# A shared expert computed in pieces inside the rounds of a capacity search, with its down projection's tokens on the partitions

## The edit

The shared expert's last two steps, its products, its down projection and its addition to `x` all move from behind the index lists into the rounds of the search.

- On PE each of rounds 0 to 3 gets one up matmul behind its count (step 2 gate, step 2 up, step 3 gate, step 3 up), and each of rounds 4 to 7 two token tiles of the down projection.
- The down projection swaps its operands: the hidden tile is the stationary one and the weights stream, so the result has the tokens on the partitions, as `x` has. The zeroed sums, the closing matmuls, the copy to `yT` and the transposes back are left out for this FFN.
- On DVE rounds 0, 1, 4 and 5 get one product each, and rounds 8 and 9 one addition to `x` each, behind the flags and ahead of the wait for the count.
- ACT does all four Gelus ahead of the experts; `hh` keeps the four products in slots of their own.
- `x_shared` is raised twice, by the two additions, and SP waits for both before it stores `x`; PE no longer waits for it.

```diff
-            sp.wait_ge(S("x_shared"), 1)
+            sp.wait_ge(S("x_shared"), 2)
...
                     mm.then_inc(S("counted"), 1)
+                    if layer == 1:
+                        shared1_beside(i)
...
-                pe.wait_ge(S("f_yT"), 2 * (layer + 1))
+                pe.wait_ge(S("f_yT"), layer + 2)
...
             def shared1():
-                return gated_steps(1, [(m, n, P) for n in range(2) for m in range(2)], 0, lambda m: sh1_sb[:, m, :],
-                                   lambda m: sh1_sb[:, 2 + m, :], lambda m: sh1_sb[:, 4 + m, :], xnT, False)
+
+                def up(s, which):
+                    m, n = s % 2, s // 2
+                    if s >= 2:
+                        pe.wait_ge(S("sg1") if which == 0 else S("h1"), s - 1)
+                    mm = pe.matmul(bank[2 * m + which][:, :], sh1_sb[:, 2 * which + m, :], xnT[:, n * 512:(n + 1) * 512], start=True, stop=True)
+                    if which == 1:
+                        mm.then_inc(S("gu1"), 1)
+
+                def down(t):
+                    pe.wait_ge(S("h1"), 2 * (t // 4) + 2)
+                    for m in range(2):
+                        mm = pe.matmul(bank[6 + t // 4][:, (t % 4) * P:(t % 4 + 1) * P],
+                                       hh[:, 2 * (t // 4) + m, (t % 4) * P:(t % 4 + 1) * P], sh1_sb[:, 4 + m, :],
+                                       start=(m == 0), stop=(m == 1), skip_group_check=True)
+                    if t % 4 == 3:
+                        mm.then_inc(S("down1"), 1)
+                return up, down
...
+            def shared1_beside(i):
+                up, down = shared1()
+                if i < 4:
+                    up(2 + i // 2, i % 2)
+                elif i < 8:
+                    down(2 * i - 8)
+                    down(2 * i - 7)
...
-                open_sums()
-                down(0)
-                up(2)
-                down(1)
-                up(3)
-                down(2)
-                down(3)
-                close_sums(1)
-                add_out(1)
-
...
-                pe.wait_ge(S("x_shared"), 1)
                 up_x(0)
...
+                def gelu1(s):
+                    act.wait_ge(S("gu1"), s + 1)
+                    if s >= 2:
+                        act.wait_ge(S("h1"), s - 1)
+                    act.activation(sg[:, s % 2, :], bank[2 * (s % 2)][:, :], ACT.Gelu).then_inc(S("sg1"), 1)
+
...
+            def shared1_beside(i):
+                if i in (0, 1, 4, 5):
+                    s = i if i < 2 else i - 2
+                    dve.wait_ge(S("sg1"), s + 1)
+                    dve.tensor_tensor(hh[:, s, :], bank[2 * (s % 2) + 1][:, :], sg[:, s % 2, :], ALU.mult).then_inc(S("h1"), 1)
+                elif i >= 8:
+                    c = i - 8
+                    dve.wait_ge(S("down1"), c + 1)
+                    dve.tensor_tensor(x[:, 4 * c:4 * c + 4, :], bank[6 + c][:, :].rearrange("p (t d) -> p t d", t=4),
+                                      x[:, 4 * c:4 * c + 4, :], ALU.add).then_inc(S("x_shared"), 1)
...
                                       ALU.is_ge).then_inc(S("compared"), 1)
+                    if layer == 1:
+                        shared1_beside(i)
                     dve.wait_ge(S("counted"), DIGITS * layer + i + 1)
```

More of the change, by code:

```diff
@@ L954, in shared1_first @@
                 pe.wait_ge(S("sh_in"), 32)
-                up(0)
-                up(1)
+                for s in range(2):
+                    up(s, 0)
+                    up(s, 1)
+            def shared1_beside(i):
[5 more added lines that the diff above has]
+                    down(2 * i - 7)
             def experts1():
-                up, down = shared1()
                 out = bank[5][:, 0:256]
@@ L1225, in experts1 @@
             def experts1():
+                def gelu1(s):
[3 more added lines that the diff above has]
+                    act.activation(sg[:, s % 2, :], bank[2 * (s % 2)][:, :], ACT.Gelu).then_inc(S("sg1"), 1)
                 for s in range(4):
-                    gated(1, ACT.Gelu, s, s, P)
-                add_out(1)
+                    gelu1(s)
                 def turned_in(e):
@@ L1293, in add_out @@
                 for c in range(2):
-                    act.wait_ge(S("f_sum"), 2 * (layer + 1))
+                    act.wait_ge(S("f_sum"), layer + 2)
                     copy(yT[:, c, :], bank[6 + c][:, :]).then_inc(S("f_yT"), 1)
@@ L1677, in experts1 @@
             def experts1():
-                for s in range(4):
-                    product(1, s, s, P)
-                add_out(1)
-                dve.sem_inc(S("x_shared"), 1)
                 def hidden(e):
@@ L1730, in add_out @@
                 for c in range(2):
-                    dve.wait_ge(S("f_out"), 2 * layer + c + 1)
+                    dve.wait_ge(S("f_out"), layer + c + 1)
                     ins = dve.tensor_tensor(x[:, 4 * c:4 * c + 4, :], bank[c][:, :].rearrange("p (t d) -> p t d", t=4),
@@ L1736, in _ @@
             for name in ("at_lg", "at_xn", "at_xT", "at_xTc", "at_p", "at_res", "at_on", "at_ot", "at_otc",
-                         "gates_used0", "h1", "h2", "down1", "down2"):
+                         "gates_used0", "h2", "down2"):
                 dve.sem_inc(S(name), CREDIT)
```

## What the kernel has to compute

```python
def _L1_ffn_ref(hidden_states, gate_w, Wg, Wu, Wd, Sg, Su, Sd):
    E, F_C, D = 16, 2.0, 128
    ...
    C = int(T * F_C / E)                                  # 128 tokens for each expert
    scores = softmax(flat_x @ gate_w.T).T
    topk_weight, topk_idx = top_k(scores, C)              # each expert chooses its tokens
    xg = flat_x[topk_idx]
    h = gelu(einsum('ecd,eid->eci', xg, Wg)) * einsum('ecd,eid->eci', xg, Wu)
    eo = einsum('eci,edi->ecd', h, Wd) * topk_weight[..., None]
    out = zeros.at[topk_idx].add(eo)
    shared = (gelu(hidden_states @ Sg.T) * (hidden_states @ Su.T)) @ Sd.T
    return out + shared                                   # Sg, Su: 256 x 128, Sd: 128 x 256
```

## Baseline

| | |
|---|---|
| runs | 847.59, 830.51, 836.44 us; median 836.44 |
| profiled execution | 840.18 us, of which the span from first to last instruction is 838.2 |
| busy share of the span | PE 70%, PEld 41%, DVE 34%, ACT 25%, POOL 17% |
| mean granted TensorE clock | 0.808 of 2.4 GHz |
| the chain that ended last, by engine | PE 54%, DVE 15%, POOL 10%, issue 8%, DMA 7%, ACT 6% |
| search of the second FFN | from about 380 to 411 us |
| ranks and index lists | to about 427 us |
| rest of the shared expert | about 427 to 441 us |
| loop over the experts | about 441 to 521 us |

### Its profile

How to read it: one execution, slowest core, us unless ns; L and a number is a source line. 1 busy time by engine, 2 the same in 40 slices (tenths; PEclk the granted TensorE clock), 3 DMA queues, 4 the chain that set the end, 5 groups by cost and what they waited for, 6 DMA issues and landing times.

```text
span 838.2 us, 7744 instructions
## 1 busy us (share of the span) xinstructions
PE 584.9 (70%) x2461; PEld 342.3 (41%) x2461; DVE 287.7 (34%) x730; ACT 208.7 (25%) x411; POOL 145.5 (17%) x152
## 2 busy tenths in 40 slices
PE   2788532899996587964277775385899777853585
PEld 1356421344443255642234443242433354542364
DVE  3465453100012233335632221245444306643021
ACT  1323100233333132311012332220211243320242
POOL 7200100000002200000033554100000262223132
PEclk9987655899999587766579998565799899975598
DMA  7300001132313000000004672000000301001300
GB/s 252 102 1 0 1 0 26 41 86 76 74 50 151 1 0 1 0 26 3 0 15 130 199 209 52 25 1 0 1 28 29 133 20 61 0 1 38 112 17 8
DMA packets 30322, 41.26 MB, mean 49 GB/s; under 512 B 5377, under 2 KB 25029, under 8 KB 30162
## 3 DMA queue, kind: packets, MB, share of 16 engines
q1 hardware_dynamic: 26610, 37.03, 13.9%
q0 software_dynamic: 3680, 3.82, 2.5%
HBM read 35.06 MB, written 6.24 MB: 49 GB/s over the span
## 4 chain that ended last, share of the span: by engine, by line
PE 54%; DVE 15%; POOL 10%; issue 8%; DMA 7%; ACT 6%; POOLq 0%; DVEq 0%; ACTq 0%
PE bank L835 7%; PE bank L841 7%; PE bank L610 6%; PE bank L639 3%; DMA xgr<-rows,idx 3%; DMA residual<-eo,idx 2%; PE bank L624 2%; PE bank L866 2%; DVE ind L1621 2%; PE bank L870 2%; POOL pr L494 2%; PE bank L756 2%; PE bank L719 2%; PE bank L772 2%; PE bank L862 2%
## 5 line engine op out<-in xcount | busy, mean ns | idle before, releaser
L835 PE MATMUL bank<-lg,wbig 128*128 128x512 f32 x128 | 65.1, 613 | 10.7 <-DVE lg L1652 10.7
L1223 ACT ACTIVATE PT<-bank 128x512 f32<-128x512 f32 x64 | 38.2, 597 | 111.4 <-PE bank L835 111.4
L841 PE MATMUL bank<-PT,wbig 128*128 128x512 f32 x128 | 62.8, 592 | 0.0
L1065 ACT ACTIVATE PT<-bank 128x512 f32<-128x512 f32 x64 | 36.1, 596 | 101.0 <-PE bank L624 81.0
L428 POOL TENSOR_TENSOR rstd<-ve,neghalf 128x8 f32<-128x8 f32 x8 | 13.2, 1647 | 228.7 <-DVE ve L1332 228.4
L1652 DVE TENSOR_TENSOR lg<-xnT,gb 128x1024 f32<-128x1024 f32 x8 | 9.8, 1226 | 96.7 <-DMA gb<-gates 96.7
L610 PE MATMUL bank<-A,xaT 128*128 128x512 f32 (+1 forms) x64 | 37.7, 718 | 7.5 <-ACT xaT L1065 7.5
L835 PEld LDWEIGHTS bank<-lg,wbig 128*128 128x128 f32 x128 | 25.1, 197 | 42.8 <-issue 42.8
L772 PE MATMUL bank<-ind,ones_bf 128*128 128x56 bf16 (+1 forms) x160 | 13.7, 250 | 38.5 <-DVE ind L1621 38.5
L624 PE MATMUL bank<-ident,pr 128*128 128x128 f32 x192 | 30.2, 309 | 10.0 <-POOL pr L494 7.4
L841 PEld LDWEIGHTS bank<-PT,wbig 128*128 128x128 f32 x128 | 24.5, 191 | 30.9 <-issue 30.9
(11 more groups left out here) (310 smaller groups left out, 1089.9 us busy)
## 6 DMA issues: line engine op xcount, KB each, us to landing
wbig<-in_fw SPq DMA_DIRECT2D x16, 768.0 KB, 5.2
wbig<-in_fw SPq DMA_DIRECT2D x8, 544.0 KB, 5.4
wbig<-in_fw SPq DMA_DIRECT2D x8, 512.0 KB, 3.4
gb<-gates SPq DMA_DIRECT2D x8, 512.0 KB, 8.8
wbig<-in_aw SPq DMA_DIRECT2D x1, 2048.0 KB, 9.4
sorted_rows<-rowpad SPq DMA_DIRECT2D x1, 1950.0 KB, 15.6
Vb<-sorted_rows SPq DMA_DIRECT2D x3, 650.0 KB, 5.8
wbig<-in_fw SPq DMA_DIRECT2D x8, 192.0 KB, 2.3
```

Source lines behind the costliest of these rows:

```text
L835: pe.matmul(bank[s % 4][:, :], wring[:, j, m * P:(m + 1) * P], xg[:, j, n * 512:(n + 1) * 512], start=True, stop=True).then_inc(S("gu0"), 1)
L841: mm = pe.matmul(bank[6 + n][:, :], wring[:, j, 512 + m * P:512 + (m + 1) * P], hh[:, s % 4, :], start=False, stop=False, skip_group_check ...
L1065: return act.activation(dst, src, ACT.Copy)
L1223: act.activation(hh[:, s % 4, :], bank[s % 4][:, :], ACT.Relu).then_inc(S("h0"), 1)
```

## Forecast, written ahead of the run

Bound: the chain of waits from the index matmul through the shared expert to the first expert's up projection. Terms −9.05 + 0.2 − 2.2 + 1.7 = −9.35 us gave 827 on a median of 836.44; range 818 to 836.

## Timing with the edit

Faster: a run takes 1.1% less time than it did.

The median went from 842.13 us (19 runs, 830.51 to 847.59) to 829.49 (19 runs, 823.11 to 842.6). Nine of the 19 runs before and five of the 19 after lay more than 1.5% above the fastest of their kernel and are left out of the ratio; over the others it is **0.9894, with a 95% interval from 0.9859 to 0.9929**: faster by 8.9 us, between 5.9 and 11.8. A second series, with its own runs of the kernel before, gave 0.9926 [0.9886, 0.9965].

What follows compares the result with a forecast made beforehand.

Steps and rivals of the forecast that it cites:

- The tail: Index matmul to first expert's up projection: it starts at 431.9 in place of 440.95, 9.05 us earlier.
- the 4 that were named as a sign of being wrong: Behind the index lists: the prediction is wrong if PE's first transpose waits more than 4 us for the gather.
- The first rival: Ahead of the expert loop: first gather lands late, at 5.5 us; −6.85 us, or 829.6; chance 0.12.
- Pieces on PE: Search rounds 0 to 7: matmuls hidden at the higher clock, 0 us; at the lower, 1.2 us at most.
- Pieces on DVE: Six search rounds: a product or addition costs 0.04 each, +0.2 us; 4.2 if no part were hidden.
- The second rival: Search: pieces don't hide, clock falls, rounds keep 3.06 us, four are stretched; −5.95 us, or 830.5; chance 0.10.
- Clock in the search: Search rounds: higher clock kept, counts of six rounds take 0.36 less each, −2.2 us; bounds 0 and −2.5.
- Cold start: Expert loop's start: PE at the lower clock after idling, between nothing and 3.5 us more; middle taken, +1.7 us.
- The third rival: Expert loop runs cold, PE paces it; with six cold experts the kernel is 6.4 us slower, 843; chance 0.08.
- The fourth: Rival: expert loop also gets shorter, scatters closer together; −13.4 us, or 823, 819 in its strong form; chance 0.10.
- wait for `eo` beyond the first three: Expert loop: the prediction is wrong if scatters beyond the first three wait for `eo`; no size given.
- The sum: Whole kernel: −9.05 + 0.2 − 2.2 + 1.7 = −9.35 us, 827 on the median of 836.44.

## Afterwards

### Why the prediction was right, point by point

**The tail, −9.05:** G fell by 9.42 and 9.26. The path was the one named. The first gather landed in 2.73, between the bound of 2.5 and the 3.0 taken, and the transpose at the lower clock took 0.48. PE's first transpose waited 3.89 us for it, just under the 4 that were named as a sign of being wrong. The first rival (a late gather) did not occur.

**Pieces on PE, 0:** right, and the room was larger than I thought. I had priced an up matmul at 1.02 by its duration against a gap of 2.13. By starts it occupies 0.92, and a second fits. The 1.2 us for pieces that stick out at the lower clock did not show: around 403 four matmuls took 2.03 in place of 2.44, and PE still waited 0.30 for the flags behind them.

**Pieces on DVE, +0.2:** in rounds with counts of 0.57 the cost was 0, and a useless one cost nothing either. The second rival fell with that, although one of its conditions came true for a while: around 403 the clock was down for some 3 us.

**Clock in the search, −2.2:** with the DVE term the sum was −2.0, and R fell by 2.00. The match to the hundredth is luck: all seven slow counts became faster (−2.5, the bound), the dip gave 0.5 back, and the DVE pieces cost nothing. That the clock is the cause, and not some other effect of the pieces, is shown by the kernel without them (42.90, counts of 0.93) and by the one with useless matmuls (40.36).

**Cold start, +1.7:** this term was mis-sized. S rose by 0.29. The clock was back within 4 us of the first up projection, nearly as soon as before, so that the lower bound held and not the middle that I took. The loop before had begun cold itself, and only the difference counts: a warm start has S = 8.2 (the new form at the old place, and both kernels with filled waits), a short cold one 9.7 to 10.0. The row from 441 to 444 that I quoted for the lower bound said just that. A longer cold start does occur, though not one that costs 3.5 more than before: in the kernel without pieces and in the one with one DVE piece more S was 11.7, 1.9 above before. Against a warm start a cold one costs 1.5 to 1.8 us when short and 3.5 when long, and the kernel before already paid 1.5.

The rule weighed there (the Trainium skill, "TensorE: Matmul & The Clock Gate", section "HAM oscillation — how this bites in real kernels") says that a tile behind a wait for a transfer begins at half the clock, and advises a loop in which PE stays warm, at the full clock. This case agrees where the wait was left empty (3.89 us, and the first up projection at 0.50) and where it was filled to its end (1.00, and S of 8.2). With 2.19 us of it left empty the up projection began at 1.00, the clock fell within it, and S was 10.78: work in a part of the wait gained nothing.

**The third rival**, a loop that runs cold and a slower kernel, did not occur: PE's clock was 0.92 from 435 to 438. **The fourth**, a shorter loop, did not either; L was 70.4 and 73.7 and lies in the spread of before or above. Scatters did wait for `eo` beyond the first three (the sixth, seventh and tenth), which was named as a sign of being wrong. It is none: in the first trace of the kernel before the sixth, ninth, eleventh and fifteenth do so too.

**The sum:** R, G and S together gave −11.1 where the terms made −9.35, the difference being the cold start (1.4) and the way to the first up projection (0.4, for the gather was issued 0.2 us sooner behind the index matmul and landed 0.27 sooner than taken). The timed 8.9 and 6.2 are 2 to 5 us less than these 11.1, and where the rest goes is not shown. The loop, which the sum put at nothing, may hold part of it: it took 67.4 to 70.9 us in the five traces whose search has no pieces (68.9 on the mean) and 69.4 to 73.7 in the eight others with the scatter first (70.8). That the timed 8.9 lies so near to the 9.35 is therefore partly luck: ahead of the loop the change won more than forecast, and elsewhere it gave some back. The time of 827 has luck in it too. It stood on a median of three, 836.44, where 19 runs gave 842.13, and the two medians of 19 lie 12.6 apart.

### What to carry to other kernels

Where a chain of short steps leaves TensorE waiting, independent work moved into the waits can make the chain itself faster: here half of the shared expert's work in the search made that 2.0 us shorter, since the clock stayed up. Count the room in such a wait from start to start, one matmul to the next, and not by durations, which reach past the next start. Before you price a cold start, read whether the old kernel has one at the same place; only the difference counts.

### What the runs showed of the hardware that was not expected

- Matmuls of zeros count as work for the clock. With the waits filled the clock stood at 1.00 from the search to the loop and the dependent steps took 51.74 us instead of 56.13. Filled in part (1.89 us of zeros, then 2.19 us of idle PE), the clock fell 1 us into the first up projection.
- A float32 matmul of 128x512 shows 1.02 to 1.10 us in a timeline at the higher clock and occupies PE for 0.86 to 0.92 when others follow.
- From the index list to the issue of the first gather 0.9 us pass, before and after, with DVE busy or idle. What fills them was not tried.
- With the gather ahead of the scatter the loop took 77.0 us in one trace, against 67.4 to 73.7 in the 13 others, and scatters waited 35.0 us in all for landings in place of 23.5. Which of the two transfers slows the other was not taken apart.
